# ScalarE in place of VectorE for the normalisation of x and of the features

## The diff under test

For every batch but the first, `xn` is made by four ScalarE activations, Identity with a scale (`rs`) and a bias (`nmr`) per token. VectorE only makes the bias, minus mean times `rs`, in one 128x4 operation. The features go the same way with `rs4` and `nmr4`. On ScalarE the x part stands behind the SiLU of q, and the features' part ahead of the copy of their transpose.

```diff
+            nmr = sb1("nmr", [P, J])
+            nmr4 = sb1("nmr4", [P, J])
...
+                def normalise_x(b):
+                    act.wait_ge(S["nmr"], b)
+                    act.wait_ge(S["aT_ps"], b)
+                    for j in range(J):
+                        o = nc.scalar.activation(tile_of(xn, j), res[:, ds(b * N + j * H, H)], ACT.Identity,
+                                                 bias=nmr[:, j:j + 1], scale=rs[:, j:j + 1])
+                    o.then_inc(S["xn"], 1)
+
+                def normalise_xf(n, rows_in):
+                    act.wait_ge(S["nmr4"], n + 1)
+                    need(act, S["xfT_ps"], n - 1)
+                    for j in range(J):
+                        o = nc.scalar.activation(x_of(rows_in, j), res[:, ds(n * N + j * H, H)], ACT.Identity,
+                                                 bias=nmr4[:, j:j + 1], scale=rs4[:, j:j + 1])
+                    o.then_inc(S["xf"], 1)
...
                         nc.scalar.activation(q_t[:, :], q_ps[:, :], ACT.Silu, bias=bqkv[:, 0:1],
                                              scale=1.0).then_inc(S["silu_q"], 1)
+                    if ahead:
+                        normalise_x(i + 1)
...
                     if project:
+                        normalise_xf(n, xf[1 - q])
                         act.wait_ge(S["xfT_ps"], n + 1)
                         copy(xf_hi[:, ds(n * N, N)], turn_ps[:, :]).then_inc(S["xf_hi"], 1)
...
-                def normalise_x(b, q):
-                    v.wait_ge(S["rs12"], b + 1)
-                    need(v, S["aT_ps"], b)
+                def normalise_first():
+                    v.wait_ge(S["rs12"], 1)
                     for j in range(J):
-                        o = v.tensor_scalar(tile_of(xn, j), res_tile(b, j), mean_of(mv[q], j), rs[:, j:j + 1],
+                        o = v.tensor_scalar(tile_of(xn, j), res_tile(0, j), mean_of(mv[0], j), rs[:, j:j + 1],
                                             ALU.subtract, ALU.mult)
                     o.then_inc(S["xn"], 1)
+
+                def means_of(t):
+                    return t[:, :].rearrange("p (j s) -> p j s", s=2)[:, :, 0]
+
+                def shift_of_x(b, q):
+
+                    v.wait_ge(S["rs12"], b + 1)
+                    need(v, S["xn"], b)
+                    v.scalar_tensor_tensor(out=nmr[:, :], in0=means_of(mv[q]), scalar=-1.0, in1=rs[:, 0:J],
+                                           op0=ALU.mult, op1=ALU.mult).then_inc(S["nmr"], 1)
...
                     if ahead and not opening:
-                        normalise_x(i + 1, 1 - q)
+                        shift_of_x(i + 1, 1 - q)
...
-                        for j in range(J):
-                            v.tensor_scalar(x_of(xf[1 - q], j), res_tile(n, j), mean_of(mv4, j),
-                                            rs4[:, j:j + 1], ALU.subtract, ALU.mult)
-                        v.tensor_copy(rows(xf[1 - q])[:, :, H], numbers[:, ds(n * J, J)]).then_inc(S["xf"], 1)
+                        v.tensor_copy(rows(xf[1 - q])[:, :, H], numbers[:, ds(n * J, J)])
+                        v.scalar_tensor_tensor(out=nmr4[:, :], in0=means_of(mv4), scalar=-1.0, in1=rs4[:, :],
+                                               op0=ALU.mult, op1=ALU.mult).then_inc(S["nmr4"], 1)
```

More of the change, by code:

```diff
@@ L225, in build @@
                      "sd_sums sd_centred s_hi_done s_lo_done "
-                     "stats1 mv1 ve12 rs12 ve_o rs_o xn xnT_ps xnT q_in k_in g_in kmax kbias exp silu_q tanh_g "
+                     "stats1 mv1 ve12 rs12 nmr nmr4 ve_o rs_o xn xnT_ps xnT q_in k_in g_in kmax kbias exp silu_q tanh_g "
                      "ekT_ps ek aT_ps aT kv_ps kvn kvh rksum kvm out_ps ssq_o on onT_ps oa u y_ps ssq_y "
@@ L888, in _ @@
                 moments_of_x(0, 0).then_inc(S["ve12"], 1)
-                normalise_x(0, 0)
+                normalise_first()
                 v.wait_ge(S["wg_psum"], 1)
```

## What the kernel has to compute

```python
def ln(t): return (t - mean(t)) / sqrt(var(t) + 1e-5)      # per token

x = x + ln(attn(ln(x)))         # 16 heads of 8, linear attention:
                                # silu(q) @ (softmax_n(k)^T @ v), layer norm with g and b, sigmoid gate, w_out
x = x + ln(ffn(ln(x)))          # 8 experts, top 2, capacity 1280, plus one shared expert
# ffn(t) = silu(t @ sg) * (t @ su) @ sd + sum over top 2 of w_e * expert_e(t)
```

## The kernel as it stood

| | |
|---|---|
| time, median of 3 runs | 738.36 us (736.47 to 738.8) |
| profiled execution | 740.87 us, span 738.8 us |
| busy over the span: TensorE / VectorE / ScalarE / GpSimd | 650.0 / 579.8 / 453.6 / 433.0 us |
| busy from 160 to 220 us (60 us): same order | 55.96 / 54.24 / 42.12 / 46.83 us |
| granted TensorE clock, 160 to 220 us | 1.00 |
| normalisation of x on VectorE, 64 operations of 128x128 | 340 ns each (median) |
| ScalarE activations of 128x128 out of PSUM (squares, 56 of them) | 279 ns each (mean) |
| one step, from one normalisation of x to the next (200.26 to 220.49) | 20.2 us |

### One profiled run, no edit

How to read it: one execution, slowest core, us unless ns; L and a number is a source line. 1 busy time by engine, 2 the same in 40 slices (tenths; PEclk the granted TensorE clock), 3 DMA queues, 4 the chain that set the end, 5 groups by cost and what they waited for, 6 DMA issues and landing times. The chain is left out here.

```text
span 738.8 us, 13588 instructions
## 1 busy us (share of the span) xinstructions
PE 650.0 (88%) x3284; PEld 493.3 (67%) x3284; DVE 579.8 (78%) x1920; ACT 453.6 (61%) x1111; POOL 433.0 (59%) x389
## 2 busy tenths in 40 slices
PE   4668999999999899997739999999999599999992
PEld 2445666676666566665528888888887488777771
DVE  5658998889888899877718777787875278999995
ACT  2646676776777676764417666666665266666662
POOL 3524778777777777787721676676766433333332
PEclk9779999999999999999959999999999799999997
DMA  7701222122221500000021333213310022222231
GB/s 237 286 15 49 68 73 73 72 72 68 67 69 42 188 7 7 8 9 5 4 80 30 102 101 106 87 63 105 96 50 28 29 90 79 92 85 85 89 106 61
DMA packets 29865, 55.12 MB, mean 75 GB/s; under 512 B 6370, under 2 KB 13522, under 8 KB 29826
## 3 DMA queue, kind: packets, MB, share of 16 engines
q1 hardware_dynamic: 23170, 44.11, 18.4%
q0 software_dynamic: 6656, 10.57, 4.1%
HBM read 26.16 MB, written 31.78 MB: 78 GB/s over the span
## 5 line engine op out<-in xcount | busy, mean ns | idle before, releaser
L368 POOL DMA_INDIRECT slot_x<-a_wide,a_slot_now x128 | 134.3, 1049 | 61.4 <-issue 36.6
L1129 POOL DMA_INDIRECT routed_y<-y_rows,dest x80 | 90.9, 1136 | 27.0 <-issue 25.9
L1240 ACT ACTIVATE gated<-bank 128x512 f32<-128x512 f32 (+1 forms) x96 | 50.6, 527 | 66.3 <-PE bank L1423 49.8
L356 POOL TENSOR_TENSOR a_rs<-a_ve,mhalf 128x4 f32<-128x4 f32 (+1 forms) x52 | 67.1, 1291 | 38.2 <-DVE a_ve L774 22.3
L1338 DVE TENSOR_TENSOR hid<-gated,bank 128x512 f32<-128x512 f32 (+1 forms) x96 | 57.2, 595 | 38.4 <-PE bank L1423 32.4
L1631 POOL TENSOR_TENSOR t_h_lo<-t_hid,t_h_hi 128x512 fp32r<-128x512 f32 x24 | 33.7, 1403 | 67.9 <-ACT t_h_hi L1575 67.9
L1421 PE MATMUL bank<-xt_hi,w_lo 128*128 128x512 f32 (+1 forms) x192 | 71.5, 372 | 1.4 <-DVE xt_lo L1329 1.4
L1580 ACT ACTIVATE t_gated<-bank 128x512 f32<-128x512 f32 x64 | 38.0, 593 | 53.6 <-PE bank L1746 52.4
L1301 POOL TENSOR_TENSOR h_lo<-hid,h_hi 128x512 fp32r<-128x512 f32 (+1 forms) x32 | 32.7, 1020 | 64.7 <-ACT h_hi L1247 64.3
L1422 PE MATMUL bank<-xt_lo,w_hi 128*128 128x512 f32 (+1 forms) x192 | 69.4, 361 | 0.0
L1423 PE MATMUL bank<-xt_hi,w_hi 128*128 128x512 f32 (+1 forms) x192 | 69.4, 361 | 0.0
(11 more groups left out here) (212 smaller groups left out, 1958.1 us busy)
## 6 DMA issues: line engine op xcount, KB each, us to landing
routed_y<-shared SPq DMA_DIRECT2D x16, 512.0 KB
routed<-routed_y SPq DMA_DIRECT2D x16, 512.0 KB, 3.5
slot_x<-a_wide SPq DMA_DIRECT2D x10, 524.0 KB, 6.6
xg<-slot_x SPq DMA_DIRECT2D x16, 262.0 KB, 2.7
res<-x SPq DMA_DIRECT2D x16, 256.0 KB, 3.0
out<-fin SPq DMA_DIRECT2D x16, 256.0 KB, 2.0
slot_x<-a_wide,a_slot_now POOLq DMA_INDIRECT x128
raw<-rg SPq DMA_DIRECT2D x8, 256.0 KB, 3.0
```

The source lines that it names most:

```text
L356: g.tensor_tensor(dst[:, 0:width], src[:, 0:width], mhalf[:, 0:width], ALU.pow).then_inc(S[done], 1)
L368: g.indirect_dma_start(out=slot_x, out_offset=bass.IndirectOffsetOnAxis(ap=slot_now[q][:, c:c + 1], axis=0), in_=row_of(xf[q], c % J), in_ ...
L1129: g.indirect_dma_start(out=routed_y, out_offset=bass.IndirectOffsetOnAxis(ap=dest[k][:, j:j + 1], axis=0), in_=y_rows[k % 2][:, j * H:(j + ...
```

## Forecast, written ahead of the run

The prediction took other engines' later endings, not VectorE's fullness, to bound the stage. A loss of 0 to 0.3 us a step, times 15, gave 0 to 4.5 us, taken as 2.5: 741 us, range 732 to 747.

## Timing with the edit

New time over old: 1.0284, so slower.

The changed kernel takes 758.02 us (756.55 to 761.26, 4 runs) against 738.58 us (736.47 to 739.2) beside it: ratio 1.0284, 95% interval 1.025 to 1.0317, so 19.4 us slower. The profiled span grew from 738.8 to 759.5 us. VectorE's busy time fell from 579.8 to 568.1 us and ScalarE's rose from 453.6 to 501.8 us.

What follows compares the result with a forecast made beforehand.

Steps and rivals of the forecast that it cites:

- VectorE's freed time: Both normalisations, attention stage: at most 1.9 us a step, some 28 us over 15 steps, almost none expected to arrive.
- the 0.1 us of the forecast: Residual update after x: VectorE gains 0.1 us, then stands idle, since GpSimd's power ends at 201.25 and the update starts at 201.39.
- The activations: Four on ScalarE at x, about 0.28 us each from the profile's table for this shape, 1.1 to 1.3 us together.
- The SiLU: Next chunk, behind x's activations: ends near 202.9 instead of 201.40, making the product that reads it 0.3 to 0.5 us late.
- The loss at x: Late product at x: partly absorbed at the features by VectorE work begun a microsecond earlier; net 0 to 0.3 us a step.
- The slack at the features: Between the end of ScalarE's copy and VectorE's low part: 0.72 us, said to absorb a delay of 0.4 to 0.6 us.

## Afterwards

### Why the prediction was wrong

The forecast was 741 us, from a loss of at most 0.3 us a step; the kernel took 758.0 us, 19.4 us more than before, because the usual full-clock step of the first stage (a step in which TensorE's granted clock stays at 1.00) grew from 20.22 to 21.75 us, and in five of ten steps the clock fell for a while and they grew to 22.5 us or more.

**The main cause.** ScalarE's four activations, and the shift operation that they wait for, were put in the way of two chains on which the step hangs, and VectorE's freed time could not be used. At x they delay the SiLU of the shared expert's next chunk, and through it the product of gate and up that VectorE makes from it, and TensorE's next products, by 0.7 us; with only x moved to ScalarE the step grew by 0.78 us and the kernel took 747.9 us. The queue of ScalarE alone makes 0.4 us of this delay: with x still normalised on VectorE and four unused activations in ScalarE's queue there, that product came 0.41 us late. At the features they delay the transposes by 0.81 us, of which 0.32 us reaches the next operation on VectorE; with only the features moved the step grew by 0.69 us and the kernel took 746.2 us. The 0.37 us between is put down to the collision below; that is argued, since no run took it out of that kernel.

The two parts alone cost 9.4 + 7.6 = 17.0 of the 19.4 us. Counted in the profiles up to the last step of the stage they cost 11.0 and 8.1 of 23.8 us, and most of the 4.8 us between goes with the stretches in which TensorE's granted clock falls to 1.2 GHz for about 3 us: five of ten steps have one with both parts, each about 0.8 us longer, one has it with the features alone, none with x alone.

**VectorE's freed time was rightly held to be worth nothing.** At x, the residual update that follows waits for GpSimd's power, so it starts 1.34 us after the step's fixed point (`kvm`, the last VectorE operation ahead of the normalisation) with the normalisation ahead of it and 1.35 us without; not even the 0.1 us of the forecast was gained. With three of four normalisations left out and nothing put in their place, the kernel took 737.3 us against 738.6 us, a ratio of 0.9983 with an interval that reaches 1.

**The activations were sized too small.** They were taken at 0.28 us each, from squares of the same shape, and four at 1.1 to 1.3 us. They last 0.479 us each (median at x), and four take 1.65 us. The squares read PSUM and carry no scale or bias tile; these read SBUF and carry both. Squares of this size that read SBUF, in the last stage, take 297 ns, so the source explains little of it. The Trainium skill, page "ScalarE: Activation LUTs", section "What ACT_TABLE_LOAD costs", gives 186 ns plus 0.833 ns per element for an activation with immediate scale and bias, about 93 ns more for each pointer operand, and an overlap of about 93 ns back to back. An estimate by that page is 186 + 107 + 186 = 479 ns, and 4 x 479 - 3 x 93 = 1637 ns for four; the trace agrees, with 479 and 1640 to 1650 ns. The SiLU came 1.8 us later, not 1.5, and the product 0.7 us, not 0.3 to 0.5.

**The loss at x was said to be absorbed later, and it is not.** This is the step that failed most. The forecast counted on VectorE's work behind the normalisation of the features, which would begin a microsecond earlier, and put the net loss of a step at 0 to 0.3 us; it was 1.53. With only x moved, where the features' normalisation stays on VectorE, everything after the late product, the next step included, is 0.7 to 0.8 us late. In the full change VectorE does catch up: it starts its normalisation of the attention output 10.84 us after `kvm`, exactly as before. But the transposes of the features hang on the shift operation and ScalarE, not on that work: ScalarE's copy of the transposes starts 1.56 us later, and VectorE then waits 0.98 us for it. Time won on one engine does not repay time lost on another that the next operation needs.

**The slack at the features was overrated.** It was put at 0.72 us and said to absorb a delay of 0.4 to 0.6 us. That 0.72 was from the end of ScalarE's copy to the low part, the subtraction on VectorE that reads it. But when the low part waits for the copy it starts 0.73 us after the copy's start, 0.13 us after its end, and in the median step the copy starts 0.11 us later than in the one that was read. So the true slack was 11.50 - 10.28 - 0.73 = 0.49 us. With only the features moved the delay was 0.81 us, and 0.32 us came through, as measured.

**A collision was not foreseen.** In the changed kernel a small VectorE operation lasts 1.95 us instead of 0.17, beside a GpSimd subtraction of 1.3 us. In the kernel before it starts 1.9 us ahead of the subtraction, in the changed one 0.6 us. A late VectorE alone does not do it: with only x moved both come 0.8 us later and the 1.9 us stay. With only the features moved, VectorE's operation comes 0.4 us later and the subtraction 0.8 us earlier, because VectorE, rid of the features' normalisation, hands GpSimd the slots for its scatters 0.75 us earlier. With that subtraction cut to 32 columns the changed kernel took 752.0 us, and the kernel before, cut the same way, 735.2 us: the collision costs about 0.5 us a full-clock step, and 2.6 of the 19.4 us in all. The Trainium skill, page "SBUF — State Buffer", section "SBUF: two separate sides", says that some VectorE operations and those of GpSimd share a pair of ports under an exclusive lock, which whichever starts first holds for its whole instruction. The trace agrees in the end of the wait: VectorE's operation ends within 0.05 us of the subtraction's end (211.97 and 211.93). It does not show the order: VectorE's record starts 0.6 us ahead of the subtraction's.

**What stays open.** Why the clock falls in just these steps was not tried. In one of them TensorE was busy 1.30 and 1.15 of 2 us before it fell, waiting for the routing mask and then for the features; in a step at the full clock it was busy 1.31 and 1.55 of 2 us at the same place. Neither part alone makes the clock fall in every second step. Also open is why the held-up operation is recorded from 0.6 us before the subtraction starts.

### What to carry to other kernels

Before moving work off the fullest engine, look at what its next operation waits for: here GpSimd's power ended 0.1 us before the normalisation did, and the freed microsecond was worth nothing. Then price the work on the engine that receives it with its own operands (a scale and a bias tile made 0.28 us into 0.48), and follow what stands behind it in that engine's queue. An engine at 70% is not free at a given point, and a delay of 0.7 us there went through the whole step.

### What the runs showed of the hardware

- A ScalarE activation of 128x128 from SBUF with scale and bias tiles takes 479 ns, four in a row 1.65 us; VectorE's subtract-and-multiply of the same size takes 340 ns, four in a row 1.11 us.
- A VectorE operation on 128x4 elements lasted 1.95 us beside a GpSimd subtraction of 1.30 us, and 0.24 us beside one of 0.27 us. The kernel before has such a hold-up too, once a step: beside its other subtraction, of 1.27 us, two VectorE operations on 128x32 elements take 1.32 us together, and 0.29 us in the changed kernel, where they stand beside none.
- With the step at 21.75 us TensorE's granted clock came down to 0.5 of full speed for about 3 us in five of ten steps. With the step at 20.9 to 21.04 us it did so in none (only x moved), one (only the features moved) and three (both moved, the subtraction cut), so the length of the step does not decide it alone.
